# Two sums of a Strassen-like matmul chain placed elsewhere: one cut by k halves behind its gelu, two handed from VectorE to adding DMAs

### Which function is being tuned?

```python
# layer 0
xn  = ln(x) * g_ssm + b_ssm
u   = scan(decay(xn), xn) + x                  # along the 1024 tokens
fn  = ln(u) * g_ffn + b_ffn
h   = gelu(fn @ W1 + bb1)                      # 1024 -> 4096
x1  = u + h @ W2 + bb2                         # 4096 -> 1024
# layer 1
std = group_norm(x1) * gamma + beta            # 32 groups
k, q, v = Wk @ std + bk, Wq @ std + bq, Wv @ std + bv
att = softmax(q @ k / sqrt(1024), axis=2).T
out = x1 + Wd @ (att @ v) + bd
```

### What does the change do?

- S1 of the units whose A isn't a weight (F2, Q, S, O) is cut by k halves, and no longer by column halves. Its first half needs the first k half of A's quarters only. The gelu of F1 that comes after an eviction is done by ScalarE one step earlier, at the end of its list of that step.
- In S, V, O and D, T1 and T4 go from VectorE (two 128x1024 operations each for a unit) to three adding DMAs on GpSimd's queue, as in F2 and Q before. So that these can only add, the signs of some quarters of K, V and O are turned; V's input is normalized by ScalarE with turned scale and bias for half of each tile.
- The bias bb2 is added to u by DMA: all of it for b = 0, half for b = 1. VectorE's 16 additions become 4.
- The moments and the steps of the group norm statistics stand in other steps.

```diff
-        def ready_a(eng, n, q):
+        def ready_a(eng, n, q, kh=1):
...
-                eng.wait_ge(gelu_done, 8 * (n // 2) + {Q2: 2, Q0: 4, Q1: 6, Q3: 8}[q])
+                eng.wait_ge(gelu_done, 8 * (n // 2) + {Q2: 1, Q0: 3, Q1: 5, Q3: 7}[q] + kh)
...
-            def s1(n, h):
+            def s1(n, kh):
+
                 if weights(n):
                     return
-                ready_a(dve, n, A21)
-                ready_a(dve, n, A22)
-                x = a_half(n, A21, h)
-                tt(x, x, a_half(n, A22, h), ALU.subtract if plus_b(n) else ALU.add).then_inc(a_sum, 1)
+                ready_a(dve, n, A21, kh)
+                ready_a(dve, n, A22, kh)
+                x, y = (quad(A_AT[n][0], q)[:, 2 * kh:2 * kh + 2, :] for q in (A21, A22))
+                tt(x, x, y, ALU.subtract if plus_b(n) else ALU.add).then_inc(a_sum, 1)
...
-                gelu(gs - 2)
                 q, h = divmod(gs, 2)
                 if q + 1 < PRODUCTS * NU:
                     b_high((q + 1) // PRODUCTS, (q + 1) % PRODUCTS, h)
+                gelu(gs - 1)
                 beside(gs)
...
-                if plus_b(n):
-                    ready_b(pool, n, B12, 0)
-                    add(quad(br, B12), w_quad(n, B11), t1_in)
+                if n == 0:
+                    pool.wait_ge(z_rdy, 3 * T)
+                    add(reg[RC][:, 0:4, :], bb2_d(4), bb_lo_in)
+                    add(reg[RC][:, 4:T, :], bb2_d(4), bb_hi_in)
+                if in_place(n):
+                    for q in (B12, B11):
+                        for kh in range(2):
+                            ready_b(pool, n, q, kh)
+                    add(quad(br, B12), w_quad(n, B11) if plus_b(n) else quad(br, B11), t1_in)
                     pool.wait_ge(b_lo, piece(n, P2, 1) + 1)
-                    add(quad(br, B21), w_quad(n, B22), t4_in)
-                    pool.wait_ge(t1_in, 16 * plus_count(n))
-                    pool.wait_ge(t4_in, 16 * (2 * plus_count(n) - 1))
+                    for kh in range(2):
+                        ready_b(pool, n, B22, kh)
+                    add(quad(br, B21), w_quad(n, B22) if plus_b(n) else quad(br, B22), t4_in)
+                    pool.wait_ge(t1_in, 16 * t_adds(n))
+                    pool.wait_ge(t4_in, 16 * (2 * t_adds(n) - 1))
                     add(quad(br, B21), quad(br, B12), t4_in)
...
-            def t1(n, kh):
-
-                if not in_place(n) or plus_b(n):
-                    return
-                ready_b(dve, n, B12, kh)
-                dve.wait_ge(b_lo, piece(n, P1, kh) + 1)
-                x = b_half(n, B11, kh)
-                tt(x, x, b_half(n, B12, kh), ALU.subtract).then_inc(t_sum, 1)
...
+                            if n in (18, 24):
+
+                                act.wait_ge(turn_rdy, 2 + b)
+                                c0 = HALF if t >= 4 else 0
+                                y, x = x[:, c0:c0 + HALF], x[:, HALF - c0:D - c0]
+                                nc.scalar.activation(y, y, ACT.Identity, bias=turned_gst(b, 3, t),
+                                                     scale=turned_gst(b, 2, t)).then_inc(xa_part, 1)
...
-                    if gs == 6 + t:
-                        add_bb(0, t)
-                    if gs == step(UNITS_F, (8, 9, 10, 10, 11, 12, 12, 13)[t]):
-                        add_bb(1, t)
+                    if t < 4 and gs == step(UNITS_F, (8, 9, 10, 12)[t]):
+                        add_bb(t)
...
-                    if gs == step(UNITS_F * (b + 1), 7):
+                    if gs == step(UNITS_F * (b + 1), 10):
                         pe.wait_ge(g_mean, b + 1)
```

More of the change, by code:

```diff
@@ L60 @@
 FIRST = (P2, P6, P7, P4)
-SIGN = [{P2: 1, P1: 1, P6: 1, P7: -1, P4: -1, P5: -1, P3: 1}, {P2: 1, P1: 1, P6: -1, P7: -1, P4: 1, P5: 1, P3: 1}]
+PLAIN, TURNED, BOTH = range(3)
+MODE = [PLAIN if k in (F1, UK) else BOTH if k in (F2, UQ) else TURNED for k in KINDS]
+SIGN = [{P2: 1, P1: 1, P6: 1, P7: -1, P4: -1, P5: -1, P3: 1}, {P2: -1, P1: 1, P6: 1, P7: -1, P4: -1, P5: -1, P3: 1},
+        {P2: 1, P1: 1, P6: -1, P7: -1, P4: 1, P5: 1, P3: 1}]
 RW, RF, RH, RC = range(4)
@@ L118, in plus_b, with turned, sign_of @@
     return int(KINDS[n] in (F2, UQ))
+def turned(n, p):
+    return KINDS[n] in (UK, UV, UO) and p in (P2, P1, P7, P5)
+def sign_of(n, p):
+    return -SIGN[MODE[n]][p] if turned(n, p) else SIGN[MODE[n]][p]
 def in_place(n):
@@ L134, in differences @@
 def differences(n):
-    return (P6,) if plus_b(n) else (P6, P7) if in_place(n) else (P6, P7, P4, P5)
+    return (P6,) if in_place(n) else (P6, P7, P4, P5)
 def a_sums(n):
@@ L145, in t_sums @@
 def t_sums(n):
-    return ["T3_0", "T3_1"] if plus_b(n) else ["T1_0", "T1_1", "T4_0", "T4_1"] if in_place(n) else []
+    return ["T3_0", "T3_1"] if in_place(n) else []
 def sum_count(n, name):
@@ L166, in ld_slot_count, with t_adds @@
                for j in range(2) if piece(m, o, j) <= piece(n, p, kh))
-def plus_count(n):
-    return sum(plus_b(m) for m in range(n + 1))
+def t_adds(n):
+    return sum(in_place(m) for m in range(n + 1))
 def x_use(n):
@@ L280, in build @@
         fn_rdy = sem("fn_rdy")
-        bb_done = sem("bb_done")
+        bb_done, bb_lo_in, bb_hi_in = sem("bb_done"), sem("bb_lo_in"), sem("bb_hi_in")
+        turn_rdy = sem("turn_rdy")
         in_w = [sem(f"in_w{q}") for q in range(4)]
@@ L285, in build @@
         t_in = [sem(f"t_in{t}") for t in range(T)]
-        xa = sem("xa")
+        xa, xa_part = sem("xa"), sem("xa_part")
         a_hi, a_lo = sem("a_hi"), sem("a_lo")
@@ L303, in col, with turned_col, turned_gst @@
             return cols[:, COL[name] + t:COL[name] + t + 1]
+        def turned_col(k, t):
+            return col("g_ssm" if k == UK else "b_ssm", t)
+        def turned_gst(b, row, t):
+            return col("bb1", (2 * b + row - 2) * T + t)
         def quad(r, q):
@@ L351, in ready_a, with ready_s1 @@
             elif k == US:
-                c_final(eng, n - 1, q)
+                c_final(eng, n - 1, q, (0, 1)[:kh + 1])
             else:
                 eng.wait_ge(att_rdy, T * (b + 1))
-        def ready_s1(eng, n, h):
+        def ready_s1(eng, n):
             if weights(n):
@@ L359, in ready_s1 @@
             else:
-                eng.wait_ge(a_sum, sum_count(n, f"S1_{h}"))
+                eng.wait_ge(a_sum, sum_count(n, "S1_1"))
         def ready_b(eng, n, q, kh):
@@ L549, in _ @@
                                 sp.dma_start(x1_d[e, i], reg[RC][:, i, :]).then_inc(x1_st, 16)
-                if gs == step(UNITS_F, 6):
+                if gs == step(UNITS_F, 4):
                     sp.wait_ge(x1_st, 16 * T)
@@ L554, in _ @@
                 if gs == step(UNITS_F + 1, 0):
-                    sp.wait_ge(bb_done, 2 * T)
+                    sp.wait_ge(bb_done, 4)
                     sp.dma_start(bb[:], a["L1_conv_bq"].partition_broadcast(P)).then_inc(bb_in, 16)
@@ L638, in w_quad, with bb2_d @@
                 return quad_in(src, q)
+            def bb2_d(m):
+                return a["L0_conv_bb2"].partition_broadcast(P).unsqueeze(1).broadcast_to([P, m, D])
             def add(dst, src, signal):
@@ L660, in _ @@
                 add(quad(ar, A11), w_quad(n, A12) if weights(n) else quad(ar, A12), s4_in)
+                if n == UNITS_F:
+                    for t in range(4, T):
+                        pool.wait_ge(t_in[t], 16 * (U_U1 + 1))
+                    add(reg[RC][:, 4:T, :], bb2_d(4), bb_hi_in)
         @block.tensor
@@ L770, in group_hooks @@
                                          start=True, stop=True).then_inc(g_mm, 1)
-                    if gs == step(UNITS_F * (b + 1), 9):
+                    if gs == step(UNITS_F * (b + 1), 12):
                         pe.wait_ge(g_dev, b + 1)
@@ L903, in a_high @@
                 elif p == P5:
-                    ready_s1(act, n, h)
+                    ready_s1(act, n)
                     src = a_half(n, A21, h)
@@ L926, in b_high @@
                         act.wait_ge(t_sum, t_count(n, f"T3_{kh}"))
-                    elif p == P5 and plus_b(n):
-                        act.wait_ge(t1_in, 16 * plus_count(n))
                     elif p == P5:
-                        act.wait_ge(t_sum, t_count(n, f"T1_{kh}"))
-                    elif p == P4 and plus_b(n):
-                        act.wait_ge(t4_in, 16 * 2 * plus_count(n))
+                        act.wait_ge(t1_in, 16 * t_adds(n))
                     elif p == P4:
-                        act.wait_ge(t_sum, t_count(n, f"T4_{kh}"))
+                        act.wait_ge(t4_in, 16 * 2 * t_adds(n))
                     else:
-                        ready_b(act, n, B_AT[plus_b(n)][p], kh)
-                    src = b_half(n, B_AT[plus_b(n)][p], kh)
+                        ready_b(act, n, B_AT[int(in_place(n))][p], kh)
+                    src = b_half(n, B_AT[int(in_place(n))][p], kh)
                 nc.scalar.activation(pb_hi[:, r % B_SLOTS], src, ACT.Copy).then_inc(b_hi, 1)
@@ L945, in evict @@
                 p, h = divmod(s, 2)
```

(84 more changed lines are left out.)

### Where does the old version spend its time?

How to read it: one execution, slowest core, us unless ns; L and a number is a source line. 1 busy time by engine, 2 the same in 40 slices (tenths; PEclk the granted TensorE clock), 3 DMA queues, 4 the chain that set the end, 5 groups by cost and what they waited for, 6 DMA issues and landing times.

```text
span 2382.7 us, 25707 instructions
## 1 busy us (share of the span) xinstructions
PE 2268.0 (95%) x10120; PEld 1857.3 (78%) x10120; DVE 1873.9 (79%) x1824; ACT 1170.8 (49%) x1250; POOL 99.3 (4%) x92
## 2 busy tenths in 40 slices
PE   4879999999999999999999999999999999999999
PEld 4767777777887877887878877788888888888887
DVE  6588987888688798777877778877876888778866
ACT  3565344345465453453544554436654544367442
POOL 1000000000000000000000000000000000000000
PEclk9699999999999999999999999999999999999999
DMA  3405535525646454354243644423215452241332
GB/s 151 159 5 150 138 87 147 150 63 137 165 132 159 159 177 100 68 124 107 71 89 89 184 100 138 110 89 78 46 71 177 118 165 40 85 106 18 89 97 80
DMA packets 135142, 263.08 MB, mean 110 GB/s; under 512 B 5616, under 2 KB 30192, under 8 KB 135024
## 3 DMA queue, kind: packets, MB, share of 16 engines
q1 hardware_dynamic: 96864, 185.88, 21.9%
q0 software_dynamic: 38016, 75.50, 18.6%
q10 hardware_dynamic: 144, 0.06, 0.0%
HBM read 206.63 MB, written 29.36 MB: 99 GB/s over the span
## 4 chain that ended last, share of the span: by engine, by line
PE 67%; DVE 23%; issue 6%; ACT 3%; DMA 0%; DVEq 0%; SPq 0%; ACTq 0%
PE ps L794 63%; DVE ring_lo L1241 4%; DVE pb_lo L1241 3%; PE tp L668 2%; PE ps L686 1%; DVE reg_w L1268 1%; DVE vs L1281 1%; DVE reg_c L1395 1%; ACT pb_hi L938 1%; DVE pb_raw L1336 1%; DVE reg_h L1268 1%; ACT reg_h L983 1%; DVE pb_raw L1335 1%; DVE reg_h L1395 1%; DVE pb_raw L1341 1%
## 5 line engine op out<-in xcount | busy, mean ns | idle before, releaser
L794 PE MATMUL ps<-pb_hi,ring_hi 128*128 128x512 f32 x3136 | 976.0, 392 | 65.6 <-DVE pb_lo L1241 39.9
L794 PE MATMUL ps<-pb_lo,ring_hi 128*128 128x512 f32 x3136 | 968.7, 390 | 0.0
L794 PE MATMUL ps<-pb_hi,ring_lo 128*128 128x512 f32 x3136 | 967.6, 390 | 0.0
L794 PEld LDWEIGHTS ps<-pb_hi,ring_hi 128*128 128x128 f32 x3136 | 583.4, 188 | 206.4 <-issue 77.1
L794 PEld LDWEIGHTS ps<-pb_lo,ring_hi 128*128 128x128 f32 x3136 | 590.5, 188 | 124.0
L794 PEld LDWEIGHTS ps<-pb_hi,ring_lo 128*128 128x128 f32 x3136 | 589.9, 188 | 124.0
L912 ACT ACTIVATE ring_hi<-reg_w 128x1024 fp32r<-128x1024 f32 x192 | 203.9, 1062 | 372.2 <-PE ps L794 315.1
L1241 DVE TENSOR_TENSOR ring_lo<-reg_w,ring_hi 128x1024 fp32r<-128x1024 f32 x192 | 234.3, 1221 | 79.7 <-ACT ring_hi L912 79.6
L912 ACT ACTIVATE ring_hi<-reg_h 128x1024 fp32r<-128x1024 f32 x108 | 115.1, 1065 | 313.6 <-PE ps L794 246.4
L1395 DVE TENSOR_TENSOR reg_c<-reg_c,ps 128x1024 f32<-128x1024 f32 x124 | 151.0, 1218 | 117.5 <-PE ps L794 117.4
L938 ACT ACTIVATE pb_hi<-pb_raw 128x1024 fp32r<-128x1024 f32 x132 | 140.1, 1061 | 175.9 <-DVE pb_raw L1342 70.0
(11 more groups left out here) (196 smaller groups left out, 1623.3 us busy)
## 6 DMA issues: line engine op xcount, KB each, us to landing
reg_w<-in_L_conv_W SPq DMA_DIRECT2D x64, 1024.0 KB, 5.4
reg_w<-in_L_conv_W POOLq DMA_DIRECT2D x32, 1024.0 KB, 8.6
reg_f<-x_scratch SPq DMA_DIRECT2D x24, 512.0 KB, 7.2
reg_w<-reg_w POOLq DMA_DIRECT2D x10, 1024.0 KB, 8.0
reg_h<-reg_h POOLq DMA_DIRECT2D x10, 1024.0 KB, 8.0
x_scratch<-reg_c SPq DMA_DIRECT2D x16, 512.0 KB, 6.6
reg_w<-in_L_conv_Wk_T SPq DMA_DIRECT2D x8, 1024.0 KB, 6.1
reg_w<-in_L_conv_Wv_T SPq DMA_DIRECT2D x8, 1024.0 KB, 5.3
```

The source lines that it names most:

```text
L794: last = nc.tensor.matmul(ps[h][:, e * HALF:(e + 1) * HALF], w[:, e * P:(e + 1) * P], m, start=p in (P1, P5, P2) and k == 0 and i == 0, st ...
```

### How fast was the old version?

| | before |
|---|---|
| median of 3 runs | 2382.59 us |
| profiled execution, its own time | 2384.46 us |
| its span | 2382.7 us |
| mean granted clock of TensorE | 0.985 |
| busy: PE / DVE / ACT / POOL | 95% / 79% / 49% / 4% |
| matmuls of the chain (L794) | 9408, from 142.6 us |
| fp32 VectorE operation of 128x1024 (L1395 reg_c) | 1218 ns |
| adding DMA of 1 MB from SBUF to SBUF (reg_h<-reg_h) | 8.0 us from issue to landing, 1.3 us of GpSimd |
| a unit of 336 matmuls with nothing in the way (the chain from 1638.96 us) | 76.43 us |
| TensorE's waits for pb_lo from 1430 us on (K to D of both) | 4.1 us, 8 times, 0.8 at most |
| TensorE's longest wait for pb_lo (unit 0) | 10.8 us |

### What did the forecast say?

TensorE bounds the chain, so only what makes it wait counts; 25 (F2) + 5 (T1, T4) + 4 (group norm) + 2 (bias) = 36 us, so 2346 us, 8 times in 10 within 2335 to 2362.

### What happened to the run time?

New time over old: 0.9752, so faster.

The kernel after takes 2324.26 us (median of 4, 2321.9 to 2326.1) against 2382.56 us (median of 4): the ratio is 0.9752 with a 95% interval of 0.9735 to 0.9769.

A forecast was written before the change was run, and what follows sets the result against it.

The forecast's parts named there:

- The F2 units, the second FFN product: Start of the eight F2 units: S1 finds its gelu done by k halves and earlier gelu, TensorE's wait closes, 25 us.
- The F1 units, the first FFN product, with the gelu: F1 units: no gain from the moved gelu in the sum; only the bias additions in unit 0, 2 us.
- T1 and T4, two of B's sums in S, V, O and D, by DMA: S, V, O, D: about 39 us off VectorE, little on the path; 4.1 us pb_lo waits, perhaps 1 issue: 5 us.
- TensorE's waits for the group norm's statistics: Group norm: the waits are 5.3 us and their steps move later, 4 to 5 us gained, 4 in the sum.
- The bias by DMA: Unit 0: only one or two bias additions stand before TensorE's 10.8 us wait, so 2 us gained.
- The DMAs fit: T4's two adds land at about 25 us into the unit, wanted at 33; T1 has over a step of slack.
- The feared case: Adds late beside 4 MB loads in S and D, 8.0 us becoming 16: 64 us lost in eight units, 2411 us.

### Why was the prediction right in its direction and too small in its size?

The main cause of the 58.3 us is the order of ScalarE's list: with the gelu one step earlier and behind B's high part, and nothing else changed, the kernel took 2344.48 us against 2383.5 us, 39.0 us of gain.

- **The F2 units, the second FFN product (forecast 25 us): right, 26.8 measured.** The prediction said that S1, the first of A's sums, stands in VectorE's in-order list, waits for the last gelu and leaves VectorE idle for 3.33 us ahead of its densest steps, and that TensorE pays about 3 us in each unit. With the gelu order alone the eight units became 26.5 us shorter. But the k halves that it named beside the earlier gelu carry none of it: with both the kernel took 2347.48 us, 3.0 more than with the order alone. S1 by k halves without the earlier gelu wasn't tried.
- **The F1 units, the first FFN product, with the gelu (forecast none but 2 us of the bias): the largest miss, 12.0 measured.** The prediction read the moved gelu only for what waits for its result; its sum put what stands behind it in ScalarE's list at nothing. Before, 1.3 us of gelu stood ahead of B's high part, which ScalarE rounds and VectorE then subtracts, and in step 5 of unit 12 VectorE idled 1.86 us for that high part; with the gelu behind it 0.63 us. With the gelu moved behind but as late as before, the F1 units were still 10.3 us shorter, while the F2 units became 7.8 us longer, as S1's idle time grew from 3.33 to 5.29 us. So the two gains have two reasons: the place in the list for F1, the earlier step for F2. Some 3 us of the 12.0 are the clock (an estimate, twice the 1.5 us measured in unit 4): before, the granted clock was 0.50 behind waits of 2.17 and 2.13 us in units 2 and 4, and with the shorter waits neither unit had weight loads at half clock. One of these two half-clock stretches was also missing in two runs whose edit doesn't touch F1 (563.9 instead of 565.8 us), so of the 12.0 us about 10 are surely the change's. The Trainium skill, in "PSUM — Partial Sum Buffer", section "Engine vs sequencer instructions", says that the queues of ScalarE and VectorE are strict first in, first out. The trace agrees: VectorE's list stood still for the whole 1.86 us, though the B sum behind it needed no gelu.
- **T1 and T4, two of B's sums in S, V, O and D, by DMA (forecast 5 us): mechanism right, size half, 10.8 measured alone.** The prediction took 4.1 us of waits for pb_lo and 1 us of the 5.2 us booked as "issue" as the price, and the other 4.2 at nothing. In unit 18, the first S, the view shows 0.5 us for pb_lo and 0.6 for "issue", 1.1 in all, while steps 4 to 6 take 17.92 us instead of 3 x 5.44 = 16.32, so 1.6 us are lost. The rest hides in how a matmul is drawn: 0.39 us long, while the next may start 0.23 us after it, so each gap shows about 0.16 us less idle time than it costs, and the pair of matmuls behind it took 0.54 us from start to start instead of 0.45.
- **TensorE's waits for the group norm's statistics (forecast 4 us): right in place, too small, 7.2 measured alone.** The prediction priced the waits at their idle time. The step of unit 8 with the wait of 2.85 us became 4.85 us shorter without it: 3.0 for the wait from start to start, 0.45 for two small matmuls that moved to another step, 1.4 for the clock. Behind the wait the granted clock was 0.51, its level of 1.2 GHz, for some 3 us, and a pair of matmuls took 0.85 us instead of 0.45. The Trainium skill, in "TensorE: Matmul & The Clock Gate", section "What's actually happening", gives the two states of 1.2 and 2.4 GHz and says that recent activity decides between them; the trace agrees, 1.00 before the wait and 0.51 right behind it.
- **The bias by DMA (forecast 2 us): about the right size, by luck.** With it put back on VectorE in the kernel after, the time was 2326.14 against 2324.26 us, within the spread of the runs, and the units were 1.5 us longer. But the prediction said that one or two of the additions stand before TensorE's 10.8 us wait. That wait ends at 142.6 us, with the chain's first matmul, the first addition starts at 188.4, and the wait is 10.8 us in every run. What the additions lengthen is a later wait in unit 0: 1.44 us with them, 0.28 without.
- **The DMAs fit: right.** The feared case, adds that land late beside the loads, didn't come: in unit 18 T4's second add was there some 15 us into the unit, against a deadline of 33 and a forecast of 25, and with T1 and T4 by DMA alone all eight units took 76.16 to 76.54 us, where an undisturbed one takes 76.16.

By unit lengths the gain beyond the forecast is 10.0 us in F1, 1.8 in F2, 5.8 in units 8 and 16 and 6.3 in S, V, O and D, less 0.2 in the rest: about 23.5 beside the 36 that were forecast.

### What carries over to other kernels?

When an operation is moved in an engine's in-order list, price both sides: who waits for its result, and who stands behind it; here the second side was worth 10 to 12 us and took one line. Price a stall by the length of the stage against an undisturbed one (5.44 us a step here), not by the idle time that a view names: that one showed 1.1 us of 1.6, and 2.85 of 4.4 where half clock followed (4.85 without the 0.45 of two small matmuls that only moved). A finer cut of an operation brings nothing where starting its producer earlier has already closed the wait.

### What was not expected of the hardware?

- Half clock behind a short wait comes and goes. In unit 4 a wait of 2.1 to 2.2 us for pb_lo had half clock behind it in before and none in two runs whose edit doesn't touch that unit: its step 8 took 9.35 us and 7.85. In unit 16 a wait of 2.4 us for the statistics stands in before and in the kernel with only T1 and T4 moved to DMAs; step 7 took 8.40 us in the first, with no half clock, and 9.97 in the second, with it. So a wait of this length cost 1.5 us more or nothing more. In unit 8, step 7, the weight loads at half clock (0.33 us instead of 0.19) behind the wait for the statistics were 7 in before, 8 with the gelu order and 15 with the k halves as well. In unit 16 there were none in the first two of these and 8 in the third, and the unit took 83.15, 83.19 and 84.35 us. The code of both units is the same in the last two kernels, so their 2.7 us aren't in the units' own instructions. But all four executions with the k halves were longer than all four without, so it isn't a matter of one execution either; why the half clock falls so in one kernel and not in the other is open.
- The chain started between 139.6 and 143.1 us in the eight profiled runs, though TensorE, VectorE and ScalarE have the same number of instructions before it in all of them. These 3.5 us are a good part of the spread of the times of one kernel (2380.83 to 2385.76 us for before). The two late ones, before and the kernel with the gelu moved behind but still two steps late (142.6 and 143.1; the others at most 141.2), were still at half clock in the prologue where after no longer was:

```profile
99.00:102.00 3.00, 3.00 (x16) 2.96 (x15) 2.46 (x5) 0.04 (x1) 0.81 (x1) 0.50 1.05 381
```

```profile
99.00:104.00 5.00, 4.51 (x35) 3.42 (x32) 5.00 (x13) 4.59 (x7) 1.15 (x1) 1.00 1.04 411
```

  The first is before, the second after. So unit lengths, which leave the prologue out, are needed to see an effect of 1 or 2 us in this kernel, and by the point above even they hold to 1.5 us only where no half clock has come or gone.
- The 24 adding DMAs of 1 MB that took over from VectorE took nothing from the loads that TensorE could feel: the three K and Q units beside unit 16 took 229.0 us without and 229.3 with them, and the eight units that use them none over 76.54 us.
